# Soft mixture of experts on one core: the combine exponentials of three batches transposed by VectorE blocks and DMAs

## The edit

ScalarE writes the combine exponentials of batches 0, 1 and 2 straight into `CT`, tokens still on partitions; batch 3 keeps `C`, the transposes on TensorE and the copies. During the experts VectorE transposes each of those twelve tiles in 32x32 blocks into free space (`negL`, `zs`), writing with a stride of four elements. Thirty-two DMAs, 16 for two batches of 256 runs of 512 bytes and 16 for the third batch of 128 runs, then move each block to its place in `CT`. The combine matmuls of these batches read `CT` with a stride of four elements. The output order becomes batch 3, 0, 1, 2. With the transposes gone, some waits of the stage of the batches change: logits(3, 0) goes ahead of tr_nm(2), and in batch 2 the first shift no longer waits for ScalarE's copy of the row, which now waits for that shift, with the second shift behind it. W times g_res moves from VectorE to ScalarE, and its constant gain into GpSimd's scale1.

```diff
@@ -160,6 +160,18 @@
         iota = CT[0:PL, B - 1, 0, :]
         ctx_sb = CT[0:PL + 1, B - 1, 1:3, :].rearrange("p j n -> p (j n)").rearrange("p (b d) -> p b d", b=B)
         ctx_sq = CT[0:PL, B - 2, 0:2, :].rearrange("p j n -> p (j n)").rearrange("p (b d) -> p b d", b=B)
+        BL = 32
+        QP = P // BL
+        turn = [negL[:, u, :, :].rearrange("p t s -> p (t s)") for u in range(2)] + [zs[:].rearrange("p b t d -> p (b t d)")[:, 0:NT * ES]]
+        turn = [a.rearrange("p (k q t) -> p k q t", k=ES // BL, t=NT) for a in turn]
+        runs2 = negL[:].rearrange("p u t s -> p (u t s)").rearrange("p (k r) -> p k r", r=BL * NT)
+        runs1 = zs[:].rearrange("p b t d -> p (b t d)")[:, 0:NT * ES].rearrange("p (k r) -> p k r", r=BL * NT)
+        CT_runs = CT[:].rearrange("p b j (g r) -> p (b j) g r", g=QP)
+        CT_tiles = CT[:].rearrange("p b j (q t) -> p b j q t", t=NT)
         h = C[:].rearrange("p t q -> p (t q)").rearrange("p (u j q) -> p u j q", u=2, j=HT)
         eo = xT[:].rearrange("p b t n -> p (b t n)").rearrange("p (j b d) -> p j b d", j=ET, b=B)
...
@@ -306,6 +320,8 @@
         G_THEN = (0, HALF, HALF + NT, NT + NT)
         W_RING = E // 2
+        Y_ORDER = (B - 1, 0, 1, 2)
         def by_pairs(ap):
             return ap.rearrange("p (k i d) -> p k d i", k=NT // 2, i=2)
@@ -329,13 +345,19 @@
             for e in range(E):
                 sp.dma_start(w1_sb[:, e, :], w1[e]).then_inc(ld_w, 16)
                 sp.dma_start(w2_sb[:, e, :, :], w2[e].rearrange("(j p) d -> p j d", p=P)).then_inc(ld_w, 16)
-            for b in range(B - 1):
-                sp.wait_ge(y_ready, b + 1)
+            for u, runs in enumerate((runs2, runs1)):
+                sp.wait_ge(turned, NT * (2 + u))
+                to = CT_runs[:, 2 * ET * u:ET * (2 + u), :, :]
+                for g in range(QP):
+                    for c in range(QP):
+                        sp.dma_start(to[c * BL:(c + 1) * BL, :, g, :], runs[g * BL:(g + 1) * BL, c::QP, :]).then_inc(ld_CT[u], 16)
+            for i, b in enumerate(Y_ORDER[:-1]):
+                sp.wait_ge(y_ready, i + 1)
                 sp.dma_start(out[b].rearrange("(p t) d -> p (t d)", t=NT), y_sb[:, b, :]).then_inc(st_y, 16)
             for t0, t1 in ((0, HALF), (HALF, NT - 1), (NT - 1, NT)):
                 sp.wait_ge(y_tile_ready, t1)
-                sp.dma_start(out[B - 1].rearrange("(p t) d -> p (t d)", t=NT)[:, t0 * D:t1 * D],
-                             y_sb[:, B - 1, t0 * D:t1 * D]).then_inc(st_y, 16)
+                sp.dma_start(out[Y_ORDER[-1]].rearrange("(p t) d -> p (t d)", t=NT)[:, t0 * D:t1 * D],
+                             y_sb[:, Y_ORDER[-1], t0 * D:t1 * D]).then_inc(st_y, 16)
             sp.wait_ge(st_y, 16 * (B + 2))
...
@@ -503,9 +525,7 @@
             def exp_C(b, t):
                 act.wait_ge(negL_ready, NT * b + t + 1)
-                if b:
-                    act.wait_ge(trC_done, NT * (b - 1) + t + 1)
-                nc.scalar.activation(C[:, t, :], negL[:, b % 2, t, :], ACT.Exp, bias=nmC[:, b, t:t + 1], scale=-1.0,
+                nc.scalar.activation(C[:, t, :] if b == B - 1 else CT[:, b, t, :], negL[:, b % 2, t, :], ACT.Exp, bias=nmC[:, b, t:t + 1], scale=-1.0,
                                      accum_out=sumC[:, b, t:t + 1]).then_inc(expC_done, 1)
             def exp_D(b, t):
@@ -522,17 +542,17 @@
                     half = negL[:, (B - 1) % 2, 0, k * ES // 2:(k + 1) * ES // 2]
                     nc.scalar.activation(half, half, ACT.Exp).then_inc(expD_done, 1)
-            def out_C(b, t):
-                act.wait_ge(trC_done, NT * b + t + 1)
-                nc.scalar.activation(CT[:, b, :, t * P:(t + 1) * P], pT[t % 2][:].rearrange("p (j q) -> p j q", q=P), ACT.Copy).then_inc(CT_ready, 1)
+            def out_C(t):
+                act.wait_ge(trC_done, t + 1)
+                nc.scalar.activation(CT[:, B - 1, :, t * P:(t + 1) * P], pT[t % 2][:].rearrange("p (j q) -> p j q", q=P), ACT.Copy).then_inc(CT_ready, 1)
             def out_rows(b):
                 act.wait_ge(nmT_done, b + 1)
                 if b:
                     act.wait_ge(shifted, G_THEN[b])
-                else:
-                    act.wait_ge(shifted_v, HALF)
+                if b != 1:
+                    act.wait_ge(shifted_v, HALF if b == 0 else V_THEN[b] + 1)
                 nc.scalar.activation(rows[:], pR[:], ACT.Copy).then_inc(rows_ready, 1)
             def round_slotsT(b):
@@ -541,10 +561,12 @@
             act.wait_ge(s_half, 1)
             nc.scalar.activation(gelu_try[:], half_neg[:, 0:1], ACT.Square).then_inc(s_table, 1)
+            act.wait_ge(ld["W"], 16)
+            act.wait_ge(ld["small"], 16)
+            nc.scalar.activation(Wg[:], W_sb[:], ACT.Copy, scale=cols[:, V_GRES:V_GRES + 1]).then_inc(s_Wg, 1)
+            nc.scalar.activation(tanh_g[:], cst[:, C_GATES:C_GATES + 2], ACT.Tanh).then_inc(s_tanh, 1)
             act.wait_ge(s_x0T, 1)
             nc.scalar.activation(xT[:, 0, :, :], pT[0][:].rearrange("p (t q) -> p t q", q=P), ACT.Copy).then_inc(s_xT0, 1)
-            act.wait_ge(ld["small"], 16)
-            nc.scalar.activation(tanh_g[:], cst[:, C_GATES:C_GATES + 2], ACT.Tanh).then_inc(s_tanh, 1)
             square_ctx(0)
             act.wait_ge(s_Wcp, 1)
             act.wait_ge(s_tanh, 1)
@@ -585,26 +607,24 @@
                 exp_C(b, 2)
                 if b + 1 < B:
                     round_x1T(b + 1)
-                    out_C(b, 0)
                     exp_C(b, 3)
                     if b:
                         round_slotsT(b - 1)
                     else:
                         scaled_product(2)
-                    out_C(b, 1)
                     out_rows(b)
                     if b == 0:
                         exp_D(0, 0)
                         exp_D(0, 1)
+                    elif b == B - 2:
+                        exp_D(b, 0)
                     if b == 1:
                         scaled_product(3)
-                    out_C(b, 2)
-                    out_C(b, 3)
-                    if b:
+                    if b == 1:
                         exp_D(b, 0)
             exp_C(B - 1, 3)
-            out_C(B - 1, 0)
-            out_C(B - 1, 1)
+            out_C(0)
+            out_C(1)
             opening_exp_D()
             for t in range(1, NT):
                 exp_D(B - 1, t)
@@ -695,9 +715,9 @@
             def shift(b, t):
                 if t == 0:
                     dve.wait_ge(nmT_done, b + 1)
-                    if b == B - 2:
-                        dve.wait_ge(rows_ready, b + 1)
+                elif t == 1 and b == B - 2:
+                    dve.wait_ge(rows_ready, b + 1)
                 dve.wait_ge(expC_done, NT * b + t + 1)
                 if b == B - 1 and t == 0:
@@ -708,7 +728,7 @@
                 nc.vector.tensor_tensor(negL[:, b % 2, t, :], p_min[b][:], negL[:, b % 2, t, :], ALU.subtract).then_inc(shifted_v, 1)
             def out_C_last(t):
-                dve.wait_ge(trC_done, NT * (B - 1) + t + 1)
+                dve.wait_ge(trC_done, t + 1)
                 nc.vector.tensor_copy(CT[:, B - 1, :, t * P:(t + 1) * P], pT[t % 2][:].rearrange("p (j q) -> p j q", q=P)).then_inc(CT_last, 1)
             def slot_scales(b):
...
@@ -884,25 +901,33 @@
                                                    b2_sb[v * S:(v + 1) * S, e:e + 1, :].broadcast_to([S, 2, D]), ALU.add)
                 last.then_inc(eo_ready, 1)
+            def turn_blocks(b, t):
+                nc.vector.transpose(turn[b][:, :, :, t], CT[:, b, t, :]).then_inc(turned, 1)
+            for t in range(NT):
+                turn_blocks(0, t)
             dve.wait_ge(ld_b2, 16)
             for e in range(E):
                 out_eo(e)
                 if e + W_RING < E:
                     round_w1(e + W_RING)
+                if e < W_RING:
+                    for t in range(HALF):
+                        turn_blocks(1 + e // 2, e % 2 * HALF + t)
             def residual2(b, t, src):
                 return nc.vector.scalar_tensor_tensor(y_sb[:, b, t * D:(t + 1) * D], src, scC[:, b, t:t + 1],
                                                       x1[:, b, t * D:(t + 1) * D], ALU.mult, ALU.add)
             dve.wait_ge(sc_ready, 1)
-            for b in range(B - 1):
-                dve.wait_ge(y_done, b + 1)
+            for i, b in enumerate(Y_ORDER[:-1]):
+                dve.wait_ge(y_done, i + 1)
                 for t in range(NT):
-                    last = residual2(b, t, pH[b][:, t * D:(t + 1) * D])
+                    last = residual2(b, t, pH[i][:, t * D:(t + 1) * D])
                 last.then_inc(y_ready, 1)
             for t in range(NT):
                 dve.wait_ge(y_tile_done, t + 1)
-                residual2(B - 1, t, last_banks[t][:, 0:D]).then_inc(y_tile_ready, 1)
+                residual2(Y_ORDER[-1], t, last_banks[t][:, 0:D]).then_inc(y_tile_ready, 1)
         @block.tensor
@@ -964,10 +989,10 @@
```

(52 more changed lines are left out.)

## The computation

```python
def reference(x, ctx_2048, mask_BxS2_if0, g_xattn, g_ffn, ...):      # x: 4 x 512 x 128
    x = x + tanh(g_xattn[0]) * _L0_xattn_ref(_layernorm(x), ctx_2048, mask_BxS2_if0, W_in, b_in, g_res, g_init)
    x = x + tanh(g_ffn[0]) * _L0_ffn_ref(_layernorm(x), norm_gamma, slot_norm_gamma, slot_embeds, w1, b1, w2, b2)
    return x

def _L0_xattn_ref(embeds, patch_embeds, patch_lens, W_in, b_in, g_res, g_init):
    h = rmsnorm(embeds, g_res)
    h = einsum('bld,ed->ble', h, W_in) + b_in
    # a decaying scan over 77 patches, then one row of it gathered for each token
    return _hnet_depool(h, rmsnorm(patch_embeds, g_init), patch_lens)

def _L0_ffn_ref(x, norm_gamma, slot_norm_gamma, slot_embeds, w1, b1, w2, b2):   # 8 experts, 64 slots each
    xn = rmsnorm(x, norm_gamma)
    sn = rmsnorm(slot_embeds, slot_norm_gamma)
    logits = einsum('bnd,esd->bnes', xn, sn)
    dispatch = softmax(logits, axis=1)                       # over the 512 tokens
    combine = softmax(logits.reshape(b, n, e * s), axis=-1)  # over the 512 slots
    slots = einsum('bnd,bnes->besd', xn, dispatch)
    h = gelu(einsum('besd,edh->besh', slots, w1) + b1[None, :, None, :], approximate=False)
    eo = (einsum('besh,ehd->besd', h, w2) + b2[None, :, None, :]).reshape(b, e * s, DIM)
    return einsum('bmd,bnm->bnd', eo, combine)
```

## Baseline

| what | value |
|---|---|
| median of 3 runs | 107.86 us (107.43 to 108.24) |
| the profiled execution, its own time | 107.68 us |
| its span in the profile | 105.8 us |
| TensorE matmuls, busy | 100.6 us (95%), 761 |
| VectorE, busy | 69.7 us (66%), 179 |
| ScalarE, busy | 60.0 us (57%), 147 |
| GpSimd, busy | 52.4 us (49%), 68 |
| granted TensorE clock | 0.999 of full |

### Profiler output for the unedited kernel

One profiled execution on the slowest core, in us unless ns is written; L12 is line 12 of the kernel. 1 busy time (PEld: TensorE's weight loads), 2 busy tenths in 40 slices (PEclk: granted clock), 3 DMA queues, 4 the chain that ended last, 5 costly groups with the idle time before them and its releaser, 6 DMA issues.

```text
span 105.8 us, 2150 instructions
## 1 busy us (share of the span) xinstructions
PE 100.6 (95%) x761; PEld 89.7 (85%) x761; DVE 69.7 (66%) x179; ACT 60.0 (57%) x147; POOL 52.4 (49%) x68
## 2 busy tenths in 40 slices
PE   5999999899999999979999999999999999999991
PEld 2578655579999997958998999999999999999990
DVE  4599989899899687887989883834443115008251
ACT  3268659696978868698975957655533450000000
POOL 5189899999977399935999200044224000000000
PEclk9999999999999999999999999999999999999999
DMA  2799999993000000000000000000000000001332
GB/s 66 221 298 393 364 340 332 332 332 104 0 0 3 0 6 0 0 0 0 6 0 0 0 0 0 6 0 0 0 3 6 0 0 0 0 6 52 146 130 69
DMA packets 8788, 8.51 MB, mean 80 GB/s; under 512 B 786, under 2 KB 6346, under 8 KB 8778
## 3 DMA queue, kind: packets, MB, share of 16 engines
q1 hardware_dynamic: 8599, 8.30, 24.5%
q10 hardware_dynamic: 179, 0.08, 0.3%
HBM read 7.33 MB, written 1.05 MB: 79 GB/s over the span
## 4 chain that ended last, share of the span: by engine, by line
PE 71%; POOL 14%; issue 4%; DMA 3%; DVE 3%; ACT 2%; SPq 1%; POOLq 0%; DVEq 0%
PE pM L1011 7%; PE pM L1205 7%; PE pL L1227 7%; PE pU L1205 7%; PE pL L964 6%; PE pL L1193 5%; PE pT L976 5%; POOL c L357 4%; PE pR L1227 3%; DMA cst<-in_small 3%; PE pV L1193 3%; POOL negL L395 2%; POOL x L370 2%; PE pR L1193 2%; PE pT L1242 2%
## 5 line engine op out<-in xcount | busy, mean ns | idle before, releaser
L405 POOL TENSOR_TENSOR w_lo<-w_sb,w_hi 128x512 fp32r<-128x512 f32 x8 | 10.2, 1274 | 16.8 <-DVE w_hi L870 12.8
L677 DVE TENSOR_SCALAR_CACHE_REDUCE negL<-pL,c 128x512 f32<-128x512 f32 x16 | 11.7, 747 | 2.3 <-PE pL L964 1.9
L395 POOL TENSOR_TENSOR negL<-rows,negL 128x512 f32<-128x512 f32 x8 | 10.1, 1280 | 5.1 <-ACT rows L536 5.1
L508 ACT ACTIVATE C<-negL,nmC 128x512 f32<-128x512 f32 x16 | 11.5, 720 | 0.5 <-DVE negL L677 0.5
L1011 PEld LDWEIGHTS pM<-zs,negL 128*128 128x128 f32 x72 | 9.4, 191 | 1.4 <-ACT negL L517 0.9
L1011 PE MATMUL pM<-zs,negL 128*128 128x129 f32 x72 | 10.3, 279 | 0.1
L517 ACT ACTIVATE negL<-negL 128x512 f32<-128x512 f32 x15 | 9.2, 633 | 1.5 <-POOL negL L395 1.3
L629 ACT ACTIVATE C<-pL,cst 128x256 f32<-128x256 f32 x16 | 6.8, 480 | 4.9 <-PE pL L1193 4.9
L527 ACT ACTIVATE CT<-pT 128x512 f32<-128x512 f32 x14 | 7.9, 602 | 1.9 <-PE pT L976 1.9
L976 PE MATMUL pT<-ident,C 128*128 128x128 f32 x64 | 8.6, 272 | 0.0
L357 POOL TENSOR_TENSOR c<-var,half_neg 128x4 f32<-128x4 f32 (+1 forms) x7 | 8.0, 1137 | 0.6
(11 more groups left out here) (216 smaller groups left out, 267.1 us busy)
## 6 DMA issues: line engine op xcount, KB each, us to landing
w_sb<-in_L_ffn_w SPq DMA_DIRECT2D x16, 256.0 KB, 6.4
x_sb<-in_x SPq DMA_DIRECT2D x4, 256.0 KB, 4.8
xT<-in_xT SPq DMA_DIRECT2D x3, 256.0 KB, 5.3
out_y<-x_sb SPq DMA_DIRECT2D x3, 256.0 KB, 2.0
b_sb<-in_L_ffn_b SPq DMA_DIRECT2D x1, 512.0 KB, 6.5
slot_raw<-in_L_ffn_slot_embeds SPq DMA_DIRECT2D x1, 256.0 KB, 3.8
CT<-in_ctx SPq DMA_DIRECT2D x1, 234.0 KB
out_y<-x_sb SPq DMA_DIRECT2D x1, 128.0 KB, 1.7
```

Of the source, the lines that this page charges most:

```text
L395: nc.gpsimd.tensor_tensor(negL[:, b % 2, t, :], rows[:], negL[:, b % 2, t, :], ALU.subtract).then_inc(shifted, 1)
L405: nc.gpsimd.tensor_tensor(w1_lo[:, e % W_RING, :], w1_sb[:, e, :], w1_hi[:, e % W_RING, :].bitcast(F32), ALU.subtract).then_inc(w_lo_ready, 1)
L508: nc.scalar.activation(C[:, t, :], negL[:, b % 2, t, :], ACT.Exp, bias=nmC[:, b, t:t + 1], scale=-1.0, accum_out=sumC[:, b, t:t + 1]).then ...
L677: nc.vector.tensor_scalar(negL[:, b % 2, t, :], pL[t % 2][:], c2[:, b, t:t + 1], None, ALU.mult, ALU.min, accum_out=nmC[:, b, t:t + 1]).th ...
```

## A guess before measuring

TensorE and VectorE were taken to limit in turns between 20 and 62 us. 107.9 less a 1.4 us gain, additions mostly in slack, gave 106.5 us, 8 times in 10 between 104.8 and 108.8.

## Measured

The kernel now needs 11.2% more time.

The changed kernel takes 119.83 us, the median of 4 runs (119.67 to 119.94), beside 107.89 us before: a ratio of 1.112, 95% interval 1.109 to 1.115. The profiled execution took 119.93 us, with a span of 118.1 us and the TensorE clock fully granted (1.0).

What follows compares the result with a forecast made beforehand.

Steps and rivals of the forecast that it cites:

- what is added lies mostly in slack: Experts: VectorE idles 1.90 us of each expert's 3.2, so two block transposes per expert (1.4 us) fit.
- the strongest way to slower: Last 48 matmuls wait on strided weight loads above 192 ns, or doubled block-transpose and DMA times: 110.5 us; slower by over 1%: 0.20.
- Block transposes: VectorE during the experts: twelve at an estimated 0.7 us, from the shift's 0.645, cost 8.4 us.
- the first four delay the first expert's output without stopping TensorE: Start of the experts: the first four block transposes make the first output late, but TensorE does not stop.
- The gain in the batches: Between 20 and 62 us: removed transposes and copies shorten VectorE's waits for TensorE, a counted gain of 1.4 us.
- The 0.83 us wait that I counted: VectorE's wait for TensorE before scaling batch 2's first logits, after transposes that go; counted as gain.
- The other wait that I counted: VectorE's 0.77 us wait for TensorE before the shift of batch 2, after transposes that go; counted as gain.
- The DMAs: Moving blocks to CT: 6144 packets of 512 bytes at 48 ns, 18 us, with about 23 us to the last use.
- The stores and the output order: End of the kernel: stores and output order were claimed to change nothing.
- Moving the product of W and the gain to ScalarE: W on ScalarE moves a small VectorE step and was claimed to be worth nothing.
- The added wait between shift and copy in batch 2: Batch 2: shifts take turns with ScalarE's copy of the row, a loss of about 0.6 us.

## Afterwards

### Why the prediction was wrong

**The main cause.** I forecast 106.5 us and measured 119.83. The combine matmuls of three batches read their weights from `CT` at a stride of four fp32 elements, 16 bytes. A load of 128x128 weights then takes 330 ns instead of 192, and the matmuls behind them follow at 0.233 us instead of 0.112. The 48 matmuls of the program are 96 pairs of load and matmul, so the last stage grew by 96 x 0.1217 = 11.7 us, and TensorE is busy through that stage, so nothing hides it. With that read alone put into the kernel before, the time was 119.12 us beside 107.75, and the last stage took 26.00 us as in the changed kernel, where it had taken 14.33; with the read alone made dense in the changed kernel, the time was 109.56 us.

**The step that failed: "what is added lies mostly in slack".** By that step the added work would fit into idle time. I priced the added instructions and the DMAs, and left the reads that changed at their old price of 192 ns. A slow load stood in my text only as one part of the strongest way to slower, 110.5 us, with one chance in five for anything slower by over 1%. That was mis-sized: the 2.6 us over the time before had no row behind it, and the runs showed 11.7 us from the reads alone, in a stage without slack. The profile before had what was needed for a warning. Loads of 192 ns each already followed at 112 ns, so that their records overlapped without a gap, and each 0.1 us more per pair costs 9.6 us over 96 pairs. A change of access pattern in the stage that ends last should have widened the range accordingly.

**Block transposes: 0.7 us estimated, 1.0 us measured.** I took the price from a dense 128x512 operation, and held that the first four delay the first expert's output without stopping TensorE. They write every fourth element, and each follows the last after 1.0 us; written densely, they follow at 0.62. Four of them in front of the first expert's output do stop TensorE, for 0.46 us, as its timeline in the changed kernel shows:

```profile
72.59 2.02 PE L1229 MATMUL pM<-w_sb,C 128*128 128x128 f32 x16 [0.46 <-DVE xT L900]
```

Two per expert then fill VectorE's idle time completely, so TensorE follows VectorE at 3.33 us per expert instead of 3.21. The experts took 1.21 us more; with dense writes they took 26.18 us against 26.16 before.

**The gain in the batches: 1.4 us forecast, 0.63 measured.** The same addition to `x` on VectorE starts at 19.04 us before and at 19.02 in the changed kernel:

```profile
19.04 0.69 DVE L663 TENSOR_TENSOR x<-pV,x 128x512 f32<-128x512 f32 x1 [0.31 <-POOL x L370]
...
19.02 0.68 DVE L683 TENSOR_TENSOR x<-pV,x 128x512 f32<-128x512 f32 x1
```

From it to the first matmul of the experts it is 43.98 to 44.00 us in the three traces without the changes in the batches, and 43.35 to 43.37 in the four with them. With block transposes, DMAs and strided reads all left out, the kernel took 107.05 us beside 107.75, 0.8% less than before (0.4 to 1.2%). The 0.83 us wait that I counted did go: batch 2's first logits were scaled at 35.97 us instead of 37.31. But it did not lie on the chain that ended last. That chain runs, in both kernels, over ScalarE's copy of the row, three GpSimd operations of 1.23 to 1.28 us and a dispatch exponential, none of which the change shortens. ScalarE's timeline of the changed kernel shows it waiting for them:

```profile
35.04 0.60 ACT L556 ACTIVATE rows<-pR 128x512 f32<-128x512 f32 x1 [1.35 <-PE pR L1019]
...
39.52 0.63 ACT L537 ACTIVATE negL<-negL 128x512 f32<-128x512 f32 x1 [1.85 <-POOL negL L417]
```

The same timeline of the kernel before, with the next batch's copy of the row:

```profile
35.52 0.60 ACT L536 ACTIVATE rows<-pR 128x512 f32<-128x512 f32 x1 [0.42 <-PE pR L994]
...
39.99 0.63 ACT L517 ACTIVATE negL<-negL 128x512 f32<-128x512 f32 x1 [1.35 <-POOL negL L395]
...
48.06 0.60 ACT L536 ACTIVATE rows<-pR 128x512 f32<-128x512 f32 x1 [0.42 <-PE pR L994]
```

The copy comes 0.48 us sooner and the exponential 0.47, where the logits came 1.34 sooner. The other wait that I counted, 0.77 us before the shift of batch 2, I had put down to transposes too. The row names TensorE, but in the kernel before this shift also waited for the copy of the row, which ran from 48.06 to 48.66 us, and it began at 48.75; in the changed kernel it no longer waits for the copy and begins at 47.59, and the copy waits for it. I added idle times of one engine, where the path runs over others.

**The DMAs: 18 us estimated from packets, 21.3 us measured, from another cause.** The time is that of 32 issues, 0.665 us each on one queue, and not that of the packets: 16 DMAs of 64 KB took as long to issue as 16 of 128 KB. In the changed kernel the slow combine hides it. With dense reads TensorE waited 0.60 us for the last one. So even without the strided reads the change loses here, by the block transposes and this wait: 109.56 us beside 107.75, a ratio of 1.016 (1.010 to 1.021).

**What held.** The stores and the output order show no cost: with block transposes, DMAs and strided reads left out, experts and combine took 26.17 and 14.33 us, as before. Moving the product of W and the gain to ScalarE shows none either: the addition to `x` named above starts at 18.66 to 19.02 us with it and at 18.80 to 19.04 without. The added wait between shift and copy in batch 2 is there, 0.74 us where I had 0.6.

### What to carry to other kernels

When a transpose is replaced by a layout, price the reader of the layout first: every load that changes its stride, times its count, in the stage that ends last. Here a stride of four fp32 elements in three of four batches took a stage that was bound by weight loads from 14.33 us to 26.00, and a stride of two cost its batch 5%. An engine's idle time is slack only for work that fits between two hand-overs, and only the idle time on the chain that ends last is a gain. The 32 small DMAs on one queue here were priced by the issue.

### What the runs showed of the hardware that I had not expected

- A load of 128x128 fp32 weights takes 192 ns at stride 1, 196 at stride 2, 330 at stride 4 and 336 at stride 8: a step between 2 and 4 elements. The Trainium skill's page "Advanced Engine Details and Errata" (section "SBUF Cachelines") has SBUF in lines of 16 bytes, with at least two accesses on a line needed for full speed. The place of the step agrees with that.
- VectorE's block transposes depend on the stride of their write: one of 128x512 fp32 elements follows the last at 0.62 us when written densely, at 1.0 us with every fourth element. No other stride of the write was measured.
- One issue on SyncE's queue takes 0.665 us for a DMA of 256 runs and for one of 128 runs of 512 bytes from SBUF to SBUF. It is not the price of every issue: most of the opening loads of the kernel before are issued about 0.5 us apart.
